# Mixture-of-experts kernel: token numbers by whole-number shifts and in pieces, first gather ahead of the other one-hot sets

### What is the reference?

```python
logits = x @ Wr + br                                   # x: 4096 x 256, 8 experts
top_vals, top_idx = jax.lax.top_k(logits, TOPK)        # TOPK = 2
w = jax.nn.softmax(top_vals, axis=-1)
cap = max(int(math.ceil(N / E * CF)), 1)               # 640
key_mat = jnp.where(flat_idx[None, :] == jnp.arange(E)[:, None], w_flat[None, :], NEG)
kv, ki = jax.lax.top_k(key_mat, cap)
valid = kv > NEG / 2
tok = flat_tok[ki]
gate = jnp.where(valid, w_flat[ki], 0.0)
xe = x[tok]                                            # the gather
h1 = jax.nn.gelu(jnp.einsum('ech,ehf->ecf', xe, W1) + b1[:, None, :], approximate=False)
y = jnp.einsum('ecf,efh->ech', h1, W2) + b2[:, None, :]
out = jnp.zeros_like(x).at[tok.reshape(-1)].add((y * gate[..., None]).reshape(-1, H))
out = _layer_norm(out.reshape(B, S, H) + hidden_states, gamma, beta)
```

### Which lines change?

1. `route`: the slots are kept as 32-bit whole numbers; `row` is the slot shifted right by 7 and `lane` the slot's low 7 bits, with a cast of each, in place of five compares and sums in float32.
2. `one_hot`: the row compare and two payloads come first, then `lane_hot` in four pieces of 1024 columns, then the three gate payloads.
3. First expert only: TensorE sums the token numbers piece by piece as `lane_hot` arrives, and the gates in a second set of 32 products into another bank; `read_slots(0)` makes `place` in three instructions straight from the first bank, and only then the gates. For all experts `place` is made before the gates, in three instructions instead of four.
4. VectorE waits until the first expert's five gathers have landed before it makes the one-hot sets of experts 1 and 2.

```diff
-            step_of(V.tensor_scalar(slot_row[:], slot[:], float(P), None, ALU.is_ge))
-            for k in range(2, CT):
-                step_of(V.scalar_tensor_tensor(slot_row[:].rearrange(flat), slot[:].rearrange(flat), float(k * P),
-                                               slot_row[:].rearrange(flat), ALU.is_ge, ALU.add))
+            step_of.beside(V.tensor_scalar(slot_row[:], slot[:], SLOT_BITS, None, ALU.logical_shift_right))
+            step_of(V.tensor_scalar(slot_lane[:], slot[:], P - 1, None, ALU.bitwise_and))
             step_of.beside(V.tensor_copy(row[:], slot_row[:]))
-            step_of.beside(V.scalar_tensor_tensor(lane[:].rearrange(flat), slot_row[:].rearrange(flat), -float(P),
-                                                  slot[:].rearrange(flat), ALU.mult, ALU.add))
+            step_of.beside(V.tensor_copy(lane[:], slot_lane[:]))
...
             def one_hot(e):
...
-                V.tensor_tensor(lane_hot[e % 2][:], repeated(lanes[:], (0, T), (1, P)), repeated(lane_e, (1, T), (0, P)),
-                                ALU.is_equal).then_inc(lane_ready, 1)
                 hot = row_hot[e % 2]
                 V.tensor_tensor(hot[:, :, 0, :], repeated(rows_of[:], (0, T), (1, CT)), repeated(row_e, (1, T), (0, CT)),
                                 ALU.is_equal).then_inc(row_ready, 1)
                 dve.wait_ge(row_ready, PAYLOADS * e + 1)
...
+                for j in range(1, PLACES):
+                    load(j)
+                for i in range(PIECES):
+                    some = slice(TP * i, TP * (i + 1))
+                    V.tensor_tensor(lane_hot[e % 2][:, some, :], repeated(lanes[:], (0, TP), (1, P)),
+                                    repeated(lane_e[:, some], (1, TP), (0, P)), ALU.is_equal).then_inc(lane_ready, 1)
+                for j in range(PLACES, PAYLOADS):
+                    load(j)
...
             def read_slots(e):
...
+                step(V.scalar_tensor_tensor(index[:, 0, :], found[:, 0, :], 0.0, spare[:], ALU.is_equal, ALU.mult))
+                step(V.scalar_tensor_tensor(index[:, 1, :], found[:, 1, :], float(P), index[:, 0, :], ALU.mult, ALU.add))
+                V.tensor_tensor(place[:, e, :], found[:, 2, :], index[:, 1, :], ALU.add).then_inc(place_ready, 1)
+                if e == 0:
+                    dve.wait_ge(slots_ready, slots_done(e))
+                    step(V.tensor_copy(filled[:, PLACES:, :], ps_first_gates[:, PLACES * CT:PAYLOADS * CT].rearrange(
+                        "p (j c) -> p j c", j=PAYLOADS - PLACES)))
                 step(V.tensor_tensor(index[:, 2, :], filled[:, 3, :], filled[:, 4, :], ALU.add))
                 step(V.tensor_tensor(gate[:, e, :], index[:, 2, :], filled[:, 5, :], ALU.add))
...
             one_hot(0)
             read_slots(0)
+            dve.wait_ge(gathered[0], 16 * CT)
             one_hot(1)
             one_hot(2)
...
+            def first_slots():
+
+                pe.wait_ge(row_ready, PLACES)
+                for bank, js in ((ps_slots, slice(0, PLACES)), (ps_first_gates, slice(PLACES, PAYLOADS))):
+                    if js.start > 0:
+                        pe.wait_ge(row_ready, PAYLOADS)
+                    for t in range(T):
+                        if js.start == 0 and t % TP == 0:
+                            pe.wait_ge(lane_ready, t // TP + 1)
+                        mm = nc.tensor.matmul(bank[:, js.start * CT:js.stop * CT], lane_hot[0][:, t, :],
+                                              row_hot[0][:, t, js].rearrange("p j c -> p (j c)"), start=(t == 0), stop=(t == T - 1))
+                    mm.then_inc(slots_ready, 1)
```

More of the change, by code:

```diff
@@ L1889, in route @@
     assert E * TH == P
+    SLOT_BITS = 7
     ctx = ExitStack()
@@ L1917, in route @@
         same, earlier = sb("same", [P, P], BF16), sb("earlier", [P, P], BF16)
-        slot, slot_row = sb("slot", [P, E, T]), sb("slot_row", [P, E, T])
+        slot, slot_row, slot_lane = (sb(n, [P, E, T], I32) for n in ("slot", "slot_row", "slot_lane"))
+        assert P == 128 and SLOT_BITS == 7
         ps_key = [ps(f"key{h}", [P, S]) for h in range(HALVES)]
@@ L2160, in experts, with steps_until, slots_read, slots_done @@
     HALF = CAP // 2
-    PAYLOADS = 6
+    PAYLOADS, PLACES = 6, 3
+    PIECES = 4
+    TP = T // PIECES
+    FIRST_STEPS, STEPS = 5, 5
+    def steps_until(e):
+        return 0 if e == 0 else FIRST_STEPS + STEPS * (e - 1)
+    def slots_read(e):
+        return FIRST_STEPS if e == 0 else steps_until(e) + 1
+    def slots_done(e):
+        return e + 2
     LATE = 2
@@ L2199, in experts @@
         ps_y = [ps(f"y{i}", [P, S]) for i in range(2)]
-        ps_slots = ps_t[1]
+        ps_slots, ps_first_gates = ps_t[1], ps_y[0]
         added, total_in, stored = sem("added"), [sem(f"total_in{i}") for i in range(B)], sem("stored")
@@ L2397, in one_hot @@
                 if e >= 2:
-                    dve.wait_ge(slots_ready, e - 1)
+                    dve.wait_ge(slots_ready, slots_done(e - 2))
                 lane_e, row_e = lane[:, e, :], row[:, e, :]
-                V.tensor_tensor(lane_hot[e % 2][:], repeated(lanes[:], (0, T), (1, P)), repeated(lane_e, (1, T), (0, P)),
-                                ALU.is_equal).then_inc(lane_ready, 1)
                 hot = row_hot[e % 2]
@@ L2405, in one_hot, with load @@
                 dve.wait_ge(row_ready, PAYLOADS * e + 1)
-                for j in range(1, PAYLOADS):
-                    load = numbers[:, j - 1, :] if j < 3 else gate_parts[:, j - 3, e, :]
-                    V.tensor_tensor(hot[:, :, j, :], hot[:, :, 0, :], repeated(load, (1, T), (0, CT)), ALU.mult
+                def load(j):
+                    number = numbers[:, j - 1, :] if j < PLACES else gate_parts[:, j - PLACES, e, :]
+                    V.tensor_tensor(hot[:, :, j, :], hot[:, :, 0, :], repeated(number, (1, T), (0, CT)), ALU.mult
                                     ).then_inc(row_ready, 1)
+                for j in range(1, PLACES):
[6 more added lines that the diff above has]
+                    load(j)
             def read_slots(e):
-                done = [6 * e]
+                done = [steps_until(e)]
                 def step(ins):
@@ L2418, in step @@
                     dve.wait_ge(fill, done[0])
-                dve.wait_ge(slots_ready, e + 1)
-                step(V.tensor_copy(filled[:], ps_slots[:, 0:PAYLOADS * CT].rearrange("p (j c) -> p j c", j=PAYLOADS)))
+                dve.wait_ge(slots_ready, 1 if e == 0 else slots_done(e))
+                found = ps_slots[:, 0:PAYLOADS * CT].rearrange("p (j c) -> p j c", j=PAYLOADS)
+                if e > 0:
+                    step(V.tensor_copy(filled[:], found))
+                    found = filled
+                step(V.scalar_tensor_tensor(index[:, 0, :], found[:, 0, :], 0.0, spare[:], ALU.is_equal, ALU.mult))
[5 more added lines that the diff above has]
+                        "p (j c) -> p j c", j=PAYLOADS - PLACES)))
                 step(V.tensor_tensor(index[:, 2, :], filled[:, 3, :], filled[:, 4, :], ALU.add))
                 step(V.tensor_tensor(gate[:, e, :], index[:, 2, :], filled[:, 5, :], ALU.add))
[L2424 to L2427, removed]
             one_hot(0)
             read_slots(0)
+            dve.wait_ge(gathered[0], 16 * CT)
             one_hot(1)
@@ L2542, in transposes @@
                     if i == 1:
-                        pe.wait_ge(fill, 6 * (min(e + 1, E - 1) if e > 0 else 0) + 1)
+                        pe.wait_ge(fill, slots_read(min(e + 1, E - 1) if e > 0 else 0))
                     elif i == 2 or e > 0:
@@ L2552, in transposes @@
                     mm.then_inc(turned, 1)
+            def first_slots():
[9 more added lines that the diff above has]
+                    mm.then_inc(slots_ready, 1)
             def slots(e):
-                pe.wait_ge(lane_ready, e + 1)
+                pe.wait_ge(lane_ready, PIECES * (e + 1))
                 pe.wait_ge(row_ready, PAYLOADS * (e + 1))
-                if e >= 1:
-                    pe.wait_ge(fill, 6 * (e - 1) + 1)
-                    pe.wait_ge(xT_ready, 3 * max(e - 2, 0) + 2)
+                pe.wait_ge(fill, slots_read(e - 1))
+                pe.wait_ge(xT_ready, 3 * max(e - 2, 0) + 2)
                 for t in range(T):
@@ L2563, in slots @@
                 mm.then_inc(slots_ready, 1)
-            slots(0)
+            first_slots()
             transposes(0)
```

### What does the profiler show before the change?

How to read it: one execution, slowest core, us unless ns; L and a number is a source line. 1 busy time by engine, 2 the same in 40 slices (tenths; PEclk the granted TensorE clock), 3 DMA queues, 4 the chain that set the end, 5 groups by cost and what they waited for, 6 DMA issues and landing times. The chain is left out here.

```text
span 1694.5 us, 23171 instructions
## 1 busy us (share of the span) xinstructions
PE 1448.3 (85%) x6906; PEld 687.2 (41%) x6906; DVE 906.6 (54%) x2098; ACT 801.0 (47%) x1455; POOL 484.3 (29%) x463
## 2 busy tenths in 40 slices
PE   3999998999899989998599989989992069999994
PEld 1232433323233325554223333333331048877773
DVE  2878777686777754432444335434426822233194
ACT  1365555464555662322487767767770021112260
POOL 3213122120303013240321122122211035556565
PEclk8799999898999999999799999999995579999997
DMA  8636163452617021120664575467435014445552
GB/s 140 137 57 84 39 71 58 53 75 42 78 28 84 23 61 52 52 91 13 87 66 76 83 87 77 75 81 90 72 53 178 6 32 112 112 115 148 137 185 86
DMA packets 130830, 135.52 MB, mean 80 GB/s; under 512 B 20574, under 2 KB 118246, under 8 KB 130726
## 3 DMA queue, kind: packets, MB, share of 16 engines
q1 hardware_dynamic: 121798, 120.33, 39.4%
q0 software_dynamic: 7920, 13.12, 3.7%
q10 hardware_dynamic: 1008, 0.92, 0.2%
HBM read 54.61 MB, written 24.64 MB: 47 GB/s over the span
## 5 line engine op out<-in xcount | busy, mean ns | idle before, releaser
L513 DVE TENSOR_REDUCE a_neg_max<-a_max 128x1 f32<-128x512 f32 x512 | 325.1, 681 | 99.2 <-PE a_max L696 93.1
L347 ACT ACTIVATE arena<-a_score 128x512 f32<-128x512 f32 x512 | 280.6, 598 | 201.2 <-PE a_score L717 195.3
L1453 ACT ACTIVATE c_probs<-c_score 128x512 f32<-128x512 f32 x512 | 268.3, 621 | 79.0 <-PE c_score L1744 63.0
L696 PE MATMUL a_max<-a_k_stack,a_q_stack 97*128 97x512 bf16 x512 | 207.3, 407 | 32.7 <-DVE a_neg_max L513 17.4
L717 PE MATMUL a_score<-a_q_stack,a_k_stack 100*128 100x512 bf16 x512 | 201.5, 397 | 20.2 <-DMA a_q_stack<-a_neg_rows 12.7
L1744 PE MATMUL c_score<-c_q_stack,c_k_stack 96*128 96x512 bf16 x512 | 156.0, 388 | 34.2 <-DMA c_q_stack<-c_parts 22.1
L2591 PE MATMUL e_ps_y<-d_w,e_hT 128*128 128x256 f32 x640 | 141.5, 383 | 3.8 <-DVE e_y L2482 3.0
L731 PE MATMUL a_pv<-arena,a_v_ones 128*32 128x512 f32 x1024 | 143.2, 633 | 0.2 <-ACT a_sums L328 0.2
L2576 PE MATMUL e_ps_h<-e_xT,d_w 128*128 128x320 f32 x512 | 142.1, 439 | 0.5 <-ACT e_xT L2362 0.5
L2369 ACT ACTIVATE e_hT<-e_ps_h,d_b 128x640 f32<-128x640 f32 x64 | 50.7, 793 | 191.4 <-PE e_ps_h L2576 191.4
L1758 PE MATMUL c_pv<-c_probs,arena 128*32 128x512 f32 x1024 | 139.1, 615 | 0.0
(11 more groups left out here) (357 smaller groups left out, 1971.5 us busy)
## 6 DMA issues: line engine op xcount, KB each, us to landing
d_w<-mw SPq DMA_DIRECT2D x16, 1024.0 KB, 7.5
a_k_stack<-a_parts SPq DMA_DIRECT2D x96, 128.0 KB, 4.3
a_q_stack<-a_parts SPq DMA_DIRECT2D x96, 128.0 KB, 6.2
c_k_stack<-c_parts SPq DMA_DIRECT2D x96, 128.0 KB, 5.5
c_q_stack<-c_parts SPq DMA_DIRECT2D x96, 128.0 KB, 7.5
a_q_stack<-fw SPq DMA_DIRECT2D x16, 512.0 KB, 4.1
a_ctxT<-ctxT SPq DMA_DIRECT2D x8, 512.0 KB, 3.8
a_values<-a_sums SPq DMA_DIRECT2D x128, 32.0 KB, 2.0
```

The source lines that it names most:

```text
L347: nc.scalar.activation(probs[:, kc, hh, :], ps_score[hh % 2][:], ACT.Exp, scale=SCALE).then_inc(probs_ready, 1)
L513: nc.vector.tensor_reduce(neg_max[:, (v // HG) % 2, s, v % HG:v % HG + 1], ps_max[(4 * v + s) % MX_RING][:], AX.X, ALU.max, negate=True).t ...
L696: nc.tensor.matmul(ps_max[(4 * v + s) % MX_RING][:], q_stack[par][0:K_MAX, v, s * P:(s + 1) * P], k_stack[par][0:K_MAX, v, :], start=True, ...
L1453: nc.scalar.activation(probs[:, kc, hh, :], ps_score[hh][:], ACT.Sigmoid, scale=SCALE).then_inc(probs_ready, 1)
```

### What were the times without the change?

| what | value |
|---|---|
| median of 3 runs | 1695.38 us (1687.7 to 1697.1) |
| the profiled execution: its own time, its span | 1696.28 us, 1694.5 us |
| busy share of the span, TensorE / VectorE / ScalarE / GpSimd | 85% / 54% / 47% / 29% |
| 1343.2 to 1351.8 us: VectorE busy, TensorE busy, granted clock | 7.13 us, 1.01 us, 0.50 |
| 1351.8 to 1363.5 us: VectorE busy, TensorE busy, GpSimd busy, granted clock | 11.63 us, 0 us, 10.47 us, 0.50 |
| 1366 to 1400 us: TensorE busy, granted clock | 30.14 us of 34, 0.86 |
| 1400 to 1600 us: TensorE busy, granted clock | 198.89 us of 200, 1.00 |
| 1600 to 1694 us: TensorE busy, granted clock | 69.95 us of 94, 0.90 |

### What did the forecast say?

The prediction took the single chain from routing to the first expert's transposes, where TensorE waits 16.71 us, as the bound; 1.1, 1.7 and 7.3 us off summed to 10.1 us, giving 1685.3 us, range 1680 to 1691 us.

### What happened to the run time?

The kernel now needs 0.53% less time.

Over 20 runs of each kernel the median is 1690.47 us for the changed kernel and 1699.37 us for the one before. The ratio is 0.9947, with a 95% interval of 0.9928 to 0.9966: faster by 9.0 us (5.8 to 12.2). Microseconds given with a ratio are worked out from that ratio, not from the two medians. The kernel before had a lower median in the three runs shown first (1695.38 us), so the difference says more than the absolute time.

What follows compares the result with a forecast made beforehand.

Steps and rivals of the forecast that it cites:

- the shifts: Split of the slots: plain shifts, masks and casts replace three compares of 1.34 us and one float32 sum; 1.1 us off.
- the pieces and the shorter way to the token numbers: First one-hot instruction to token numbers, 8.6 us: TensorE follows the pieces, leaving about three 0.2 us instructions behind; 1.7 us off.
- the gather: First expert's five gather issues, 12.35 us apart first to last, span 5.0 us with VectorE idle; 7.3 us off.
- All on the path: The 10.1 us saved before the first expert's transposes carries through almost whole, as TensorE is busy 198.89 of 200 us behind.
- slower case: TensorE's clock stays at 0.50 behind the transposes: 29 us of full-speed time takes 58, kernel about 1709 us; slower, chance 0.04.
- I see no new wait: One-hot sets of experts 1 and 2 end about 12 us after the gather; first needed after half the first expert's products.
- a slow first gather: First expert's gather: slow issues have another cause than VectorE, such as a cold first gather; only 3 to 6 us gained.

### Why was the prediction right?

**The main cause, shown.** The changed kernel is 9.0 us faster (ratio 0.9947, 0.9928 to 0.9966). Most of that is the first expert's gather: GpSimd's issues no longer stand still behind VectorE's one-hot instructions of 4.42 us. From the token numbers to the first transpose 15.28 us passed before and 8.30 us after. With nothing but the wait added to the kernel before (VectorE idles until the rows have landed), that stage fell to 8.26 us and the time by 7.1 us (2.9 to 11.6; ratio 0.9958, 0.9932 to 0.9983). The rest, some 3 us of shifts, pieces and a shorter way to the token numbers, is read from the rows of the traces alone: no run had only these, and the times with and without them, 9.0 and 7.1 us, cannot be told apart.

**The sum was right, term by term.** The prediction took 1.1 us off for the shifts, 1.7 for the pieces and the shorter way to the token numbers, 7.3 for the gather: 10.1 us. The traces show 1.31, 1.94 and 6.98: 10.23 us. (The gather fell a little short: its five issues begin 5.28 us apart from first to last, not 5.0, as the first takes 1.21 us.) The predicted time, 1685.3 us, lies 5.2 us under the measured median; 4.0 us of that come from where it was counted, the first three runs of the kernel before (1695.38 us), which over 20 runs takes 1699.37 us. Luck had a hand in the rest: the measured 1690.47 us lies 0.5 us inside the end of the range (1680 to 1691 us), and the gain of 0.53% just passes the 0.5% for which the prediction gave a chance of 0.66, with an interval (0.34 to 0.72%) that reaches to both sides of it.

**"All on the path" held for most of it.** The prediction let the whole saving of the chain reach the end, since TensorE was waiting there and is busy behind it. From the first transposes to the fourth expert's slot sums 62.96 us pass before and 63.21 us after. That 0.25 us is the best of four executions: the three experiments built on the changed kernel (VectorE not held back, busy with reductions, busy with casts) have the same products of TensorE there, and took 64.37, 64.93 and 63.64 us, while the kernel before with the wait alone took 62.94. So 0.25 to 2.0 us of the saving were lost on this stretch. The prediction's slower case, a granted clock that stays at 0.50 behind the transposes, did not come: over 34 us it was 0.87, against 0.86 before.

**"I see no new wait" held for the slots, not quite for the second expert's rows.** The prediction held that VectorE could put the next one-hot sets off without making TensorE wait. The second expert's slot sums do start without a wait, though VectorE idled 7.1 us before it began their one-hot set. But TensorE then waits 2.48 us for the second expert's gather instead of 2.05, and its clock falls. For each kernel, a row of TensorE's timeline and then the window from 1394 to 1398 us (columns of a window: length, busy time and count of TensorE, its weight loads, VectorE, ScalarE, GpSimd, then the granted clock, DMA share and GB/s). Before:

```profile
1393.95 1.10 PE L2548 MATMUL e_ps_t<-ident,e_xe 128*128 128x128 f32 x8 [2.05 <-DMA e_xe<-n_rows,e_place]
```

```profile
1394.00:1398.00 4.00, 3.76 (x22) 3.24 (x23) 0.00 (x0) 1.45 (x3) 0.00 (x0) 1.00 0.01 4
```

After:

```profile
1394.88 1.90 PE L2574 MATMUL e_ps_t<-ident,e_xe 128*128 128x128 f32 x8 [2.48 <-DMA e_xe<-n_rows,e_place]
```

```profile
1394.00:1398.00 4.00, 3.12 (x13) 2.71 (x14) 0.00 (x0) 1.47 (x3) 0.00 (x0) 0.63 0.00 0
```

After the longer pause the clock is granted at 0.63 instead of 1.00, the same eight transposes take 1.90 us instead of 1.10, and from the first of them to the second expert's first products 20.14 us pass instead of 18.88. That is 1.7 us given back, the wait included; most of it had been won just before, where the clock rose earlier behind the first transposes (0.95 instead of 0.65 in the stretch 5 to 10 us behind their start) and the first activation followed them after 6.64 us instead of 7.62. Why the clock rose earlier there is not shown; with the reductions beside the gather that stretch had 0.64. The last of the five gathers landed 3.73 us after its issue instead of 2.71. A load of instructions (one packet of 0.02 MB) stands among the gathers' packets in the changed kernel and in the three kernels built on it, where the wait was 2.24 to 2.48 us, and neither in the one before nor in that with the wait alone, where it was 2.05 and 2.00 us; that it delayed the gather is argued, not shown.

**The mechanism was right in kind, and is now narrower.** The prediction read from the trace that issues beside an idle VectorE take 0.95 us, and named a slow first gather as what might spoil the gain. A first issue takes 1.21 us in every kernel where no long VectorE instruction is running when it starts, so a cold start costs 0.26 us. What holds an issue back is the kind of VectorE instruction running beside it: a compare of two inputs in SBUF did (5.11 and 4.03 us), a cast of float32 to bfloat16 did (4.22 and 2.73 us), a maximum reduction of 4.41 us did not (0.95 us). And beside compares it holds for the length of an instruction, not of a row of them: with the one-hot set in four pieces and no wait at all, no issue took over 1.96 us and the stage took 9.54 us. So the change holds two cures for one stall: either alone brings most of it (15.28 to 8.26 us for the wait, 15.28 to 9.54 us for the pieces in their new order, behind the row compare), and together they give 8.30 us. What the pieces and the order are worth apart was not run.

The Trainium skill, SBUF — State Buffer, section Who interferes with whom, describes a pair of paths to SBUF that VectorE and GpSimd share, held for a whole instruction: copies and casts can contend for it, when their operands allow VectorE's modes that use both paths, and an instruction with two inputs in SBUF contends with whatever on GpSimd reads SBUF. The traces agree for all three kinds: a reduction left the issues at 0.95 us, a cast and a compare did not. The same section of the Trainium skill tells of a probe in which a two-input instruction did not stall a DMA; here the two-input compare did hold the gather's issues (5.11 and 4.03 us), and the measurement decides.

**Open.** The last stage, from the first products of the last expert's second matrix to the end, is 2.4 us longer in the one profiled execution of the changed kernel (45.07 against 42.66 us); TensorE waits there 4.57 us for VectorE instead of 2.96. In the other kernels with the same code in this stage it was 43.87 us (VectorE not held back), 44.05 us (reductions) and 42.91 us (casts), and in the kernel before with the wait alone 42.94 us. So the stage differs by up to 2.2 us between executions of the same code, and one of them is as short as before; whether a part of the 2.4 us belongs to the change is open. The measured 9.0 us (5.8 to 12.2) would fit both.

### What carries over to other kernels?

Where GpSimd issues a gather that TensorE is waiting for, look at what VectorE runs at that moment: an issue of 4 to 5 us among others of 1 us, ending about 1 us behind a long VectorE instruction, was here a stall and not a slow transfer. Here two things cured it: pieces of about 1.15 us with short instructions ahead of them (9.54 us instead of 15.28 from the token numbers to the first transpose), or holding the instruction back until the rows had landed (8.26 us). A maximum reduction beside the issues did them no harm (8.24 us). Then look for how much slack the held work has: here the second expert's one-hot set was done 8.8 us before its sums began.

### What was not expected of the hardware?

- Casts held one issue twice, in the one run that had them: 4.22 us, over the ends of two casts of some 2.3 us, while compares that followed one another in pieces held an issue only once. Why is not shown.
- The new order also cured a stall that cost nothing: the fifth scatter of an expert, issued beside the next one-hot set, fell from 5.49 to 1.55 us. It begins at 1416.31 us, beside the short row instructions and 0.51 us ahead of the first piece; the next two gather issues meet the pieces and take 1.90 and 1.93 us, where the first two behind the held scatter took 1.02 and 0.98 before. Costliest groups of GpSimd, before and after (busy, mean ns, idle before):

```profile
L2322 POOL DMA_INDIRECT sum_rows<-e_y,e_place x30 | 66.7, 2224 | 85.7 <-DVE e_y L2509 85.7
```

```profile
L2335 POOL DMA_INDIRECT sum_rows<-e_y,e_place x30 | 47.1, 1569 | 98.4 <-DVE e_y L2535 98.4
```

  GpSimd is busy 20 us less there and waits 13 us longer for VectorE's rows; between the fourth expert's slot sums and the last expert's products the time stayed the same to the hundredth (221.78 us).
- Pauses of TensorE of 2.00 and 2.05 us before the second expert's transposes left its granted clock at 1.00 in two kernels. In four others pauses of 2.24 to 2.48 us in the same place were followed, in one of the next two stretches of 4 us, by 0.57 to 0.78. After the 2.48 us the transposes themselves ran at half speed (1.90 us); after 2.42 us beside the reductions they still took 1.10 us, and the clock fell behind them.
